# Flamingo block with a routed MoE: the first shared quarter among the attentions of batches 2 and 3, and the residual added by VectorE from the banks

### What does this kernel compute?

```python
x = x + tanh(g_xattn) * einsum('emk,enk->emn', quant_dequant(layernorm(x)), quant_dequant(ctx_2048))
# x: 4 batches of 256 tokens of 256; ctx_2048: (4, 256, 256)
xt = layernorm(x).reshape(1024, 256)
top_p, top_i = lax.top_k(softmax(xt @ gate_w), 2)       # 8 experts, 160 places for each of the two choices
for k in range(2):                                      # tokens past an expert's places are dropped
    h = gelu(buf @ w1 + b1)                             # 256 -> 1024
    y = h @ w2 + b2 + gelu(buf @ wd) @ wu               # 1024 -> 256, and a low-rank side path of 32
    out = out + y[token's place] * top_p[k]
sh = gelu(xt @ sw1 + sb1) @ sw2 + sb2 + gelu(xt @ swd) @ swu
x = x + tanh(g_ffn) * (out + 0.2 * sh)
```

### What does the change do?

- `add_from_banks` on VectorE replaces ScalarE's `attention_out` for batches 0 to 2; batch 3 was added so already. The next attention now waits for VectorE's adds.
- TensorE's list from the column maxima to `up` of the first expert is written out anew. Slices 0 to 6 of the first shared quarter lie among the attentions of batches 2 and 3; `up` and `down` of the shared quarters are interleaved slice by slice, and the first dispatch lies within the second half of `down` of quarter 1.
- ScalarE's, VectorE's and GpSimd's lists follow in new orders (splits of the shared weights, gelus, stats, routing).
- The softmax's exponential goes from ScalarE to GpSimd, as a power of e; ScalarE calls gelu once at the start on unused data.
- `h_hi`, `h_lo`, `gl` become separate buffers for the two parities, so those of unit 0 no longer share memory with the attention stage. The two buffers for powers of two become one, of one batch. The transposes of batch 1 and the column maxima get other banks.

```diff
-            def attention_out(b):
-                for t in range(TB):
...
-                            last = act.activation(attn[:, k, t, n * P:(n + 1) * P], ACC[t][:, k * S + n * P:k * S + (n + 1) * P],
-                                                  ACT.Copy, scale=xc_scale[:, i, n, k:k + 1])
-                last.then_inc(attn_done, 1)
...
+            def add_from_banks(b):
+
+                dve.wait_ge(scales_there, b + 1)
+                dve.wait_ge(attn_ps, TB * (b + 1))
+                for k in range(KD):
+                    for t in range(TB):
+                        for n in range(TB):
+                            i, cut = TB * b + t, slice(n * P, (n + 1) * P)
+                            last = dve.scalar_tensor_tensor(x_sb[:, i, cut], ACC[t][:, k * S + n * P:k * S + (n + 1) * P],
+                                                            xc_scale[:, i, n, k:k + 1], x_sb[:, i, cut], ALU.mult, ALU.add)
...
+                last.then_inc(attn_done, 1)
...
 # TensorE's list
-            transpose_ctx(2)
...
-            transpose_x(2)
-            attention(2)
-            transpose_x2(1)
-            transpose_ctx(3)
-            transpose_x(3)
-            attention(3)
...
-            up(0, {0: lambda: logits(0), 4: rest_of_attention_stage, 7: slot_counts})
-            up(1, {6: slot_table})
...
+            transpose_ctx(2)
+            transpose_x(1)
+            transpose_x2(0)
+            attention(1)
+            transpose_ctx(3)
+            transpose_x(2)
+            up(0, range(0, 2))
+            attention(2)
+            up(0, range(2, 5))
+            transpose_x(3)
+            transpose_x2(1)
+            up(0, range(5, 6))
+            attention(3)
+            up(0, range(6, 7))
+            logits(0)
+            up(0, range(7, 8))
+            logits(1)
+            up(0, range(8, FU))
+            up(1, range(0, 2))
+            transpose_x2(2)
+            down(0, 0, range(0, 2))
+            up(1, range(2, 3))
+            down(0, 0, range(2, 4))
+            transpose_x2(3)
+            up(1, range(3, 5))
+            logits(2)
+            logits(3)
...
+            slot_counts()
...
+            slot_table()
...
+            dispatch(0, 0)
+            down(1, 1, range(3, 6))
+            dispatch(0, 1)
+            down(1, 1, range(6, FU))
+            up(3, between={4: slot_weights})
...
 # VectorE's list around the residuals
+            round_ctx(2)
+            add_from_banks(0)
+            second_stats(0)
...
+            split_w2(0, 0)
+            round_x(2)
+            x2t_low(0)
+            split_w2(0, 1)
+            add_from_banks(1)
+            second_stats(1)
+            round_x(3)
+            both_scales(3)
+            second_norm(1)
+            add_from_banks(2)
+            second_stats(2)
+            x2t_low(1)
+            add_from_banks(3)
```

More of the change, by code:

```diff
@@ L125, in flamingo_moe_block @@
         x2t_lo = sb("x2t_lo", [P, KD, T], f32r)
[L127 to L136, removed]
+        h_hi, h_lo, gl = [sb("h_hi0", [P, FT, EC], f32r)], [sb("h_lo0", [P, FT, EC], f32r)], [sb("gl0", [P, FU, EC])]
+        with ExitStack() as early:
+            xy, cy = (early.enter_context(nc.sbuf_tensor(name, [P, NT, D], f32)) for name in ("xy", "cy"))
+            power = early.enter_context(nc.sbuf_tensor("power", [P, TB, D], f32))
+            xm, cm = (early.enter_context(nc.sbuf_tensor(name, [P, NT, D], bf16)) for name in ("xm", "cm"))
+            xq_t = early.enter_context(nc.sbuf_tensor("xq_t", [P, B, KD, S], bf16))
+        h_hi.append(sb("h_hi1", [P, FT, EC], f32r))
+        h_lo.append(sb("h_lo1", [P, FT, EC], f32r))
+        gl.append(sb("gl1", [P, FU, EC]))
         lg = sb("lg", [P, NT, E])
@@ L387, in _, with w1_high, wd_high, split_w1 @@
                 act.dma_start(ctx_sb[:, TB * b:TB * (b + 1), :], ctx_d[:, TB * b:TB * (b + 1), :]).then_inc(c_in[b], 16)
[L388 to L395, removed]
+            def w1_high(u, k):
+                if k == 0:
+                    act.wait_ge(w1_in, 16 * (wset(u) + 1))
+                    if u:
+                        act.wait_ge(hidden_ps, FU * u)
+                act.activation(w1_hi[:, k, :], w1_raw[:, k, :], ACT.Copy).then_inc(w1_hi_done, 1)
+            def wd_high(u):
                 act.activation(wd_hi[:, :, :, :], wd_src(u).unsqueeze(2).broadcast_to([P, KD, 3, R]),
                                ACT.Copy).then_inc(wd_hi_done, 1)
-            def split_w2(u, c):
+            def split_w1(u):
+                for k in range(KD):
+                    w1_high(u, k)
+                wd_high(u)
+            def w2_high(u, c):
                 buf = w2_buf(u)
@@ L421, in hidden_hi, with gelu, gelus @@
                     two = slice(2 * p, 2 * p + 2)
-                    act.activation(h_hi[:, par, two, 0:n], gl[par][:, two, 0:n], ACT.Copy).then_inc(h_hi_done, 1)
+                    act.activation(h_hi[par][:, two, 0:n], gl[par][:, two, 0:n], ACT.Copy).then_inc(h_hi_done, 1)
                 else:
                     act.activation(hs[0:LR, par, 0:n], gl[par][0:LR, FT, 0:n], ACT.Copy).then_inc(h_hi_done, 1)
[L426 to L440, removed]
+            def gelu(u, f):
+                n, par = cols(u), u % 2
+                act.wait_ge(hidden_ps, FU * u + f + 1)
+                if u > 1:
+                    act.wait_ge(h_split, PAIRS * (u - 2) + f // 2 + 1)
+                src = H_PS[f % 3]
+                if f == FT:
+                    act.activation(gl[par][0:LR, f, 0:n], src[0:LR, 0:n], ACT.Gelu).then_inc(gelu_done, 1)
+                else:
+                    c = NBIAS - FT + f if is_shared(u) else (u - NQ0) * FT + f
+                    act.activation(gl[par][:, f, 0:n], src[:, 0:n], ACT.Gelu, bias=bias_t[:, c:c + 1]).then_inc(gelu_done, 1)
+            def gelus(u, fs=range(FU)):
+                for f in fs:
+                    gelu(u, f)
                     if is_shared(u) and (f % 2 == 1 or f == FT):
-                        hidden_hi(u, par, f // 2)
-                    if between and f in between:
-                        between[f]()
+                        hidden_hi(u, u % 2, f // 2)
             def dispatch_hi(e, g):
@@ L516, in _ @@
             act.activation(tanh_g[:, :], gates[:, :], ACT.Tanh).then_inc(tanh_done, 1)
-            scale_x(0)
+            act.activation(warm[:, :], gates[:, :], ACT.Gelu)
+            scale_ctx(0)
+            centre(2)
+            x_out(0)
+            w1_high(0, 0)
+            scale_ctx(1)
+            scale_ctx(2)
             ctx_out(0)
-            scale_ctx(1)
-            centre(2)
             scale_x(1)
-            x_out(0)
-            attention_out(0)
-            scale_ctx(2)
+            w1_high(0, 1)
+            scale_x(2)
+            ctx_out(1)
+            act.wait_ge(small_in, SMALL)
+            wd_high(0)
+            scale_ctx(3)
             centre(3)
-            ctx_out(1)
+            ctx_out(2)
+            w2_high(0, 0)
             x_out(1)
-            scale_x(2)
-            attention_out(1)
-            scale_ctx(3)
+            scale_x(3)
             x2t_high(0)
[L532 to L538, removed]
+            w2_high(0, 1)
             act.wait_ge(bias_ps, 1)
             act.activation(bias_t[:, :], H_PS[1][:, 0:NBIAS], ACT.Copy).then_inc(bias_done, 1)
-            split_w2(0, 0)
-            x_out(3)
[L543 to L547, removed]
+            x_out(2)
+            act.wait_ge(bias_done, 1)
+            gelu(0, 0)
+            gelu(0, 1)
+            hidden_hi(0, 0, 0)
+            gelu(0, 2)
+            ctx_out(3)
+            x_out(3)
+            x2t_high(1)
+            gelus(0, range(3, FU))
+            gelu(1, 0)
+            wu_high(0)
+            gelu(1, 1)
+            x2t_high(2)
+            hidden_hi(1, 1, 0)
+            gelu(1, 2)
+            x2t_high(3)
+            gelus(1, range(3, FU))
+            gelus(2, range(0, FT))
+            w1_high(3, 0)
+            gelus(2, range(FT, FU))
+            w1_high(3, 1)
+            wd_high(3)
+            dispatch_hi(0, 0)
+            dispatch_hi(0, 1)
+            gelus(3)
+            for u in range(2, UNITS - 2):
                 e = u + 2 - NQ0
-                if 0 <= e < E:
+                if e < E:
                     dispatch_hi(e, 0)
@@ L562, in _ @@
                     expert_out(u, 1)
[L563 to L567, removed]
+                gelus(u + 2)
             for c in range(2):
@@ L641, in _ @@
                 inverse_std(b, mean_var, rstd, ln1_stats, ln1_rstd)
-                if b == 2:
-                    gated_scales(1)
+            gated_scales(1)
+            w1_low(0)
+            w1_low(1)
+            inverse_std(0, mean_var2, rstd2, ln2_stats, ln2_rstd)
             table_consts()
-            for b in range(B):
+            for b in range(1, B):
                 inverse_std(b, mean_var2, rstd2, ln2_stats, ln2_rstd)
[L647 to L651, removed]
+            pool.wait_ge(ex_in_done, 2)
```

(239 more changed lines are left out.)

237 lines of the change are left out of this document (80 added, 157 removed).

### What did one profiled run look like?

How to read it: one execution, slowest core, us unless ns; L and a number is a source line. 1 busy time by engine, 2 the same in 40 slices (tenths; PEclk the granted TensorE clock), 3 DMA queues, 4 the chain that set the end, 5 groups by cost and what they waited for, 6 DMA issues and landing times.

```text
span 259.1 us, 4309 instructions
## 1 busy us (share of the span) xinstructions
PE 222.3 (86%) x1600; PEld 214.7 (83%) x1600; DVE 179.3 (69%) x376; ACT 152.6 (59%) x309; POOL 94.3 (36%) x94
## 2 busy tenths in 40 slices
PE   0378457589799999999999999999999999999960
PEld 0357346489699999999999999999999999999950
DVE  3776480656898785997859679497796885967301
ACT  2668809165576864845859466585594765858000
POOL 3327017110007231140006818458186350724640
PEclk9999956658999999999999999999999999999996
DMA  6795110107901207047083564744837548171363
GB/s 226 262 205 147 44 40 0 40 0 241 285 3 54 92 25 231 3 135 281 3 317 42 143 249 53 276 119 86 324 40 203 186 52 318 25 194 9 44 131 122
DMA packets 26125, 34.02 MB, mean 131 GB/s; under 512 B 4493, under 2 KB 22857, under 8 KB 26057
## 3 DMA queue, kind: packets, MB, share of 16 engines
q1 hardware_dynamic: 21016, 26.67, 31.7%
q0 software_dynamic: 3968, 5.25, 12.0%
q10 hardware_dynamic: 1120, 1.84, 2.1%
HBM read 28.76 MB, written 6.55 MB: 136 GB/s over the span
## 4 chain that ended last, share of the span: by engine, by line
PE 69%; DVE 13%; ACT 6%; DMA 6%; issue 2%; POOL 2%; POOLq 1%; SPq 0%; DVEq 0%
PE ps L693 19%; PE ps L695 19%; PE ps L694 19%; PE ps L722 3%; DMA acc_rows<-y_sb,tok_idx 2%; ACT xg L502 2%; PE ps L903 2%; POOL acc_rows L673 2%; DMA x_sb<-acc_rows 2%; PE ps L920 2%; DVE stats L1000 2%; DVE x_sb L1080 2%; DMA ctx_sb<-in_ctx_dram 1%; ACT xy L472 1%; PE ps L859 1%
## 5 line engine op out<-in xcount | busy, mean ns | idle before, releaser
L440 ACT ACTIVATE gl<-ps,bias_t 128x320 f32<-128x320 f32 (+1 forms) x96 | 48.1, 507 | 41.4 <-PE ps L695 41.2
L673 POOL DMA_INDIRECT acc_rows<-y_sb,tok_idx x24 | 45.3, 1888 | 70.1 <-DVE y_sb L1190 63.3
L660 POOL DMA_INDIRECT xg<-x_rows,tok_idx x24 | 30.4, 1268 | 45.5 <-DVE tok_idx L1294 19.9
L1148 DVE TENSOR_TENSOR h_lo<-gl,h_hi 128x640 fp32r<-128x640 f32 (+1 forms) x48 | 37.0, 780 | 6.6 <-ACT h_hi L422 5.5
L693 PE MATMUL ps<-xgt_hi,w_hi 128*128 128x320 f32 x128 | 40.1, 313 | 0.0
L695 PE MATMUL ps<-xgt_hi,w_lo 128*128 128x320 f32 x128 | 39.6, 310 | 0.0
L694 PE MATMUL ps<-xgt_lo,w_hi 128*128 128x320 f32 x128 | 39.6, 309 | 0.0
L1146 DVE CAST h_hi<-gl 128x640 fp32r<-128x640 f32 x32 | 15.7, 492 | 24.0 <-ACT gl L440 23.8
L694 PEld LDWEIGHTS ps<-xgt_lo,w_hi 128*128 128x128 f32 x128 | 24.1, 188 | 0.0
L693 PEld LDWEIGHTS ps<-xgt_hi,w_hi 128*128 128x128 f32 x128 | 24.1, 188 | 0.0
L695 PEld LDWEIGHTS ps<-xgt_hi,w_lo 128*128 128x128 f32 x128 | 24.0, 188 | 0.0
(11 more groups left out here) (202 smaller groups left out, 610.5 us busy)
## 6 DMA issues: line engine op xcount, KB each, us to landing
w_raw<-in_L_ffn_w_dram SPq DMA_DIRECT2D x16, 1024.0 KB, 6.8
w_raw<-in_L_ffn_sw_dram SPq DMA_DIRECT2D x4, 1024.0 KB, 8.1
x_sb<-in_x_dram SPq DMA_DIRECT2D x4, 256.0 KB, 5.1
ctx_sb<-in_ctx_dram ACTq DMA_DIRECT2D x4, 256.0 KB, 5.5
x_rows<-x SPq DMA_DIRECT2D x4, 256.0 KB, 2.1
acc_rows<-x_sb SPq DMA_DIRECT2D x4, 256.0 KB, 3.8
wu_raw<-in_L_ffn_wu_dram SPq DMA_DIRECT2D x3, 256.0 KB
out_dram<-acc_rows ACTq DMA_DIRECT2D x1, 768.0 KB, 4.6
```

The source lines that it names most:

```text
L440: act.activation(gl[par][:, f, 0:n], src[:, 0:n], ACT.Gelu, bias=bias).then_inc(gelu_done, 1)
L660: pool.indirect_dma_start(out=xg[0:n, (e % 2) * CH + c, :], out_offset=None, in_=x2_rows[:, :], in_offset=bass.IndirectOffsetOnAxis(ap=tok ...
L673: pool.indirect_dma_start(out=acc_rows[:, :], out_offset=bass.IndirectOffsetOnAxis(ap=tok_idx[0:n, col:col + 1], axis=0), in_=y_sb[0:n, e ...
L1148: dve.tensor_tensor(lo, src, hi.bitcast(f32), ALU.subtract).then_inc(h_split, 1)
```

### What were the times without the change?

| | before |
|---|---|
| median of 3 runs | 261.85 us (261.68 to 262.26) |
| the profiled execution | 260.86 us, span 259.1 us |
| TensorE matmul busy | 222.3 us (86%) |
| VectorE busy | 179.3 us (69%) |
| ScalarE busy | 152.6 us (59%) |
| GpSimd busy | 94.3 us (36%) |
| mean granted TensorE clock | 0.946 |

### Did it help?

New time over old: 0.9384, so faster.

| | before | after |
|---|---|---|
| median | 261.76 us (261.39 to 262.26, 4 runs) | 245.66 us (245.36 to 246.02, 4 runs) |
| ratio | | 0.9384, 95% interval 0.9363 to 0.9405 |
| span of the profiled execution | 259.1 us | 243.8 us |
| TensorE matmul busy | 222.3 us | 217.1 us |
| last attention starts (batch 3) | 52.6 us | 43.7 us |

The span is 15.3 us shorter: TensorE is idle for 26.7 us instead of 36.8 (10.1 less) and busy for 217.1 instead of 222.3 with the same 1600 matmuls (5.2 less).

What follows compares the result with a forecast made beforehand. The prediction took TensorE to decide the time from about 66 us, leaving gains only in the attention stage. It summed 5.5 + 2.5 + 1 = 9 us, less about 1 us for new waits: 8 us, so 253.8 us, range 246.5 to 260.5.

Steps and rivals of the forecast that it cites:

- New orders, ScalarE's lost exponential and the later dispatch: Engine lists' new orders, the exponential leaving ScalarE and the later first dispatch: counted as nothing in the forecast.
- What bounds the kernel: From about 66 us TensorE decides the time, so only its work done earlier, in the attention stage before 62 us, pays.
- The slices in the idle time: Attention stage: seven shared-quarter slices, 7 us at half clock, fall into TensorE's idle time; 5 to 6 us won.
- the 8.0 us that were idle: TensorE's idle time before the change in 31 to 34 and 43 to 49 us, 9 us together, which slices could fill.
- The shorter way from attention to residual: Fused adds replace ScalarE's scaling and two adds: 1.3 us less for each of three batches, counted as 2.5 us.
- The clock: A busier TensorE may keep its full clock longer, counted as 1 us.
- The way to the other side: Slices queued ahead of batch 3's transposes wait for ScalarE and VectorE, delaying routing and first dispatch: 264 us; slower 0.14.

### Why the forecast of half the gain was wrong

**The main cause of the outcome.** VectorE's rounding constants for x of batches 2 and 3 (`xm`, which TensorE's transposes of x wait for) stood in its list behind residual and statistics of the batch before, and TensorE stood still for them for 10.5 us, until 35.0 and until 48.6 us, working at a granted clock of 0.50 after it. The change moved them ahead, and the wait became 0.6 us. With only these two moved back, the kernel after took 254.99 us, 9.3 of the 16.1 us lost. With only these two moved up in the kernel before it took 256.35 us, 5.5 won by the medians, and with GpSimd's subtraction of the first w1 also out of VectorE's way 252.88 us, 9.1 us won.

**The step that failed.** The forecast wrote of "New orders, ScalarE's lost exponential and the later dispatch I take as nothing". The orders were the largest part: the two roundings alone, moved back in the kernel after, cost 9.3 of the 16.1 us. The trace showed it: TensorE's waits named VectorE's `xm` with 10.5 us in two waits, and VectorE's timeline had it made 7 us after its input was there. The forecast took the idle time as given and asked what would be put into it, not what caused it.

**What bounds the kernel** (TensorE from 66 us on, so that only the attention stage can pay): right in the main. TensorE is busy for all of 110 to 150 us in both kernels; from 66 to 110 us it is idle for 2.3 of 44 us before and 2.2 after, in the kernel before most of that by 70 us.

**The slices in the idle time, 5.5 us won out of seven slices of 1 us:** the mechanism was right, the size somewhat less. With the slices behind the attentions the kernel after took 249.76 us, so they bring 4.1 us. The count and the price were off as well. TensorE's list puts six slices ahead of the attention of batch 3, and the seventh behind it. At a granted clock of 0.50 the six matmuls of a slice start 0.21 us apart in the trace before, so a slice is 1.3 us there and not 1; in the kernel after, at 1.00, three slices fill 38.68 to 40.91 us, 0.74 each, and six would be 4.5 us (an estimate from these three). They don't fill the 8.0 us that were idle, since that hole is mostly closed by the order; and with the old order of the rounding they could not fill its first half, as they stand behind the transposes that wait: with the two roundings moved back TensorE waited 5.3 us there, slices or not.

**The shorter way from attention to residual, 2.5 us:** for the kernel before this was about right, where the residual alone brought 3.5 us (1.3 to 4.7). In the kernel after it is nothing: with ScalarE scaling again it took 245.20 us. In the kernel before the rounding stood behind the residual, and the waits on it shrank from 10.5 to 8.7 us as the residual came sooner. That nothing is left once it doesn't stand there, because VectorE's 0.9 us more per batch and ScalarE's 2.2 us less weigh the same, is argued and not shown. The gains of the two parts can't be added.

**The clock, 1 us:** the direction was right, the size stays open. The granted clock is 1.00 from about 31 us on, where it was 0.50 in most of 34 to 60 us, and TensorE's busy time fell by 5.2 us for the same matmuls. But busy time isn't time won. With the roundings moved up and w1's low part on VectorE it fell by 4.9 us, and 3.2 of these lie before 25 us, where the lists are the same and TensorE did the same 72 matmuls. Windows of 0 to 25 us, TensorE alone, in the kernel before and then in that one:

```profile
0.00:25.00 25.00, 12.86 (x72) 1.00 0.81 217
```

```profile
0.00:25.00 25.00, 9.66 (x72) 1.00 0.83 217
```

The attention that followed came only 0.4 us earlier (25.08 for 25.49), so most of the 3.2 us became idle time. How much of the 16.1 us the clock brought, these traces can't separate.

**The way to the other side** (TensorE stuck at slices in front of the transposes of batch 3, 264 us) did not come: the waits on `xm` were 0.4 us at most, and the last attention came 8.9 us earlier.

**What is not explained.** 9.3 and 4.1 us are 13.4 of 16.1 us. The other 2.7 us can lie in the rest of the orders (context and x swapped at the start, down products between the slices, routing among them), in the place of GpSimd's subtraction of the first w1, which now comes before 24 us, and in what the parts do to each other; no run separates them. The parts were taken out one at a time, so that their losses add up isn't shown either.

### What carries over to other kernels?

Before asking what could fill an engine's idle time, look up what each wait ends on, and whether the releaser could have done its work earlier: an operation that was ready at 27.4 us and stood in the list until 34.5 us is a move of one line, and here two such moves were worth more (9.3 us) than six slices of filling (4.1 us). Price two parts that shorten the same chain together, not one by one. And when VectorE's work moves, look at what GpSimd does in the same microseconds.

### What did the runs show of the hardware?

GpSimd's work held up VectorE's. With the rounding of x moved up in the kernel before, two normalizations on VectorE took 4.76 us for 0.73 while GpSimd subtracted two times 1024 columns from operands in SBUF (4.68 us); with that subtraction on VectorE they took 0.73 again and the kernel 3.5 us less (256.35 to 252.88). By the Trainium skill's page "SBUF — State Buffer", section "Who interferes with whom", the two engines share a pair of ports that goes to one of them for a whole instruction; the trace agrees here, as VectorE's first operation started just behind GpSimd's first (35.29 and 35.21 us) and its last ended just behind GpSimd's last (40.05 and 39.89 us). The kernel after has it too, at 16.5 and 21.4 us, on VectorE and then on GpSimd:

```profile
16.72 2.16 DVE L1116 TENSOR_TENSOR x_gain<-x_rec,rstd 128x4 f32<-128x4 f32 x1
...
21.74 2.46 DVE L1104 TENSOR_SCALAR cm<-power 128x512 bf16<-128x512 f32 x1
```

```profile
16.51 2.35 POOL L657 TENSOR_TENSOR w_lo<-w_raw,w_hi 128x1024 fp32r<-128x1024 f32 x1 [0.31 <-ACT w_hi L398]
21.43 2.48 POOL L657 TENSOR_TENSOR w_lo<-w_raw,w_hi 128x1024 fp32r<-128x1024 f32 x1 [2.57 <-ACT w_hi L398]
```

A multiply of four columns takes 2.16 us there, where the other three in the stage take 0.16. Taking that work from GpSimd in the kernel after wasn't tried.

Not every instruction of GpSimd does it. During the 12.26 us of the power below, which also reads and writes SBUF, VectorE's subtractions with both inputs in SBUF took their usual 0.7 us, so for this pair of instructions page and measurement differ, and the measurement decides:

```profile
67.83 0.69 DVE L1212 TENSOR_TENSOR h_lo<-gl,h_hi 128x512 fp32r<-128x512 f32 x1
```

The row of the granted clock doesn't show all of TensorE's slow stretches. In the kernel before a transposing matmul with `pos_ident` took 0.31 us from 35 to 43 us, where the clock reads 0.50, and 0.22 us from 23.3 to 29.1, where it reads 1.00; but it took 0.31 us from 11.3 to 22.2 us too, where the row also reads 1.00. So the duration of one kind of matmul is worth a look beside that row.

The exponential as a power is slow on GpSimd, 12.26 us where ScalarE's took 0.26 on the same tile. ScalarE's instruction before, then GpSimd's after:

```profile
L566 ACT ACTIVATE ex<-ex_in x1: 263/263/263, 80.3 to 80.3; 128x72 f32<-128x72 f32 x1
```

```profile
59.97 12.26 POOL L677 TENSOR_TENSOR ex<-euler,ex_in 128x72 f32<-128x72 f32 x1 [9.31 <-DVE ex_in L1288]
72.42 1.23 POOL L686 DMA_INDIRECT xg<-x_rows,tok_idx  x1 [0.19 <-issue]
```

The token table is written at 68.9 us (start) and the first gather is issued at 72.4, behind the power; TensorE then waits 1.9 us for gathered rows. That these 1.9 us come from the power is argued from the trace and wasn't tested.
